# MLP chunks in halves of 256 rows with two inner tiles to a bank, input loaded by batch, and another order of first transfers and constants

## What was changed

The 512-row chunk keeps its place but is computed in two halves `v` of 256 rows (one batch each). In a half, two inner tiles of 256 columns share a bank, so the nine tiles take five banks, and H has an axis for the half. The last chunk of block 2 is dealt as two pieces, one for each half (`SPLIT`). A chunk is able to start when the batches that it names are ready. The input comes in eight loads, one for each batch: that of batch 0 first, the others from SyncE's queue with the preparation of later batches. PT's load is held until the first batch is turned to columns. Some fills of constants go from VectorE to GpSimd. The model of landings, `Wire`, replaces `LANDS`, and some estimated durations and `SLACK` are changed.

```diff
-LANDS = dict(w_back=6.0, w_keep=5.8, g1_in=3.3, g2_in=4.0, x_in=7.5, w_in=5.0, w2_in=6.0, cond_in=5.0, tv_in=3.3)
+SIZES = dict(x_in=295, w_in=442, cond_in=345, w2_in=442, w_back=1400, w_keep=1400, g1_in=147, g2_in=295, tv_in=295, tv_out=295, out=295, v_in=640, wp1_in=350, p_in=74)
 AHEAD = 3
 NEAR = 0.1
+LATE = ("dconsts",)
 TABLES = dict(exps="exp", t_exp="exp", g_exp="exp", gelu="gelu", silu="silu")
-SLACK, BIAS = -0.6, 0.2
+SPLIT = {(2, 3): [(0,), (1,)]}
+SLACK, BIAS = -0.5, 0.2
...
+class Wire:
+
+
+    def __init__(self):
+        self.clock = 0.0
+
+    def land(self, kb, issue):
+        self.clock = max(self.clock, issue + 0.2) + kb / 270
+        return max(self.clock + 1.6, issue + 2.1)
...
-        consts = do(pool, "consts", 8.0, incs=1)
-        xt_ones = do(dve, "xt_ones", 2.5)
-        dconsts = do(dve, "dconsts", 2.0, after=consts)
+        consts = do(pool, "consts", 3.2, incs=1)
+        zeros = do(dve, "zeros", 0.4)
+        xt_ones = do(pool, "xt_ones", 5.5, incs=7)
+        dconsts = do(dve, "dconsts", 4.4, after=consts)
         c_in = do(sp, "c_in", 0.1, incs=16)
-        x_in = [do(act, "x_in", 0.1, incs=16, raises=f"x_in{q}", q=q) for q in range(4)]
-        for t in range(NT):
-            XW[t] = [x_in[t // 4]]
-        silu = do(act, "silu", 0.5, src=c_in, zero=xt_ones)
+
+        def x_load(lane, b):
+            if b < B and not XW[2 * b]:
+                XW[2 * b] = XW[2 * b + 1] = [do(lane, "x_in", 0.45, incs=16, raises=f"x_in{b}", b=b)]
+
+        x_load(act, 0)
+        silu = do(act, "silu", 0.5, src=c_in, zero=zeros)
...
+                x_load(sp, b + 3)
...
+                while any(f is None for f in rE1.free):
+                    yield "wait"
...
-            if b % 2:
-                ms.ready.add((L, b // 2))
+            ms.ready.add((L, b))
...
-        g2_rd, h_rd, hw = [[]], [[]], {}
-
-        def up(L, e, c):
-            done = []
-            xt = [TW[t] for t in range(4 * c, 4 * c + 4)]
+        g2_rd, h_rd, hw = [[]], [[], []], {}
+
+        def up(L, e, c, vs):
             acts, lows = [], []
 
             def activate():
-                m, j, mt = acts.pop(0)
+                v, m, j, mt = acts.pop(0)
                 tables("gelu")
                 gi, _, gf = rG.take()
-                a = do(act, "gelu", 1.02, L=L, m=m, j=j, gi=gi, src=mt, free=[gf, h_rd[0]])
+                a = do(act, "gelu", 1.02 if m < 8 else 0.62, L=L, v=v, m=m, j=j, gi=gi, src=mt, free=[gf, h_rd[v]])
                 rP.free[j] = [a]
-                lows.append((m, gi, a))
+                lows.append((v, m, gi, a))
 
             def low():
-                m, gi, a = lows.pop(0)
-                lane, cost = sooner([a], (pool, 1.3), (dve, 0.7))
-                d = do(lane, "h_lo", cost, raises=f"h_lo_{lane.name}", m=m, gi=gi, src=a, free=h_rd[0])
+                v, m, gi, a = lows.pop(0)
+                lane, cost = sooner([a], (pool, 1.3 if m < 8 else 0.8), (dve, 0.7 if m < 8 else 0.45))
+                d = do(lane, "h_lo", cost, raises=f"h_lo_{lane.name}", v=v, m=m, gi=gi, src=a, free=h_rd[v])
                 rG.free[gi] = [d]
-                done.append([a, d])
+                hw[v].append([a, d])
 
             turns["asks"].add("gelu")
             held = False
-            for m in range(9):
-                if not held and (len(acts) == AHEAD or not taken("gelu")):
-                    yield from hold("gelu")
-                    held = True
-                yield from slot(rP)
-                _, j, pf = rP.take()
-                mt = do(pe, "up_mm", mm_cost(7, 512), m=m, c=c, j=j, w=tok["w1"], x=xt, free=pf)
-                for _ in range(2 if len(acts) > 1 else 1):
-                    if lows:
-                        low()
-                    if acts and held:
-                        activate()
-                acts.append((m, j, mt))
-                yield "free"
+            for v in vs:
+                hw[v] = []
+                xt = [TW[t] for t in (4 * c + 2 * v, 4 * c + 2 * v + 1)]
+                for m in range(0, 9, 2):
+                    if not held and (len(acts) == AHEAD or not taken("gelu")):
+                        yield from hold("gelu")
+                        held = True
+                    yield from slot(rP)
+                    _, j, pf = rP.take()
+                    mt = do(pe, "up_mm", mm_cost(14 if m < 8 else 7, 256), v=v, m=m, c=c, j=j, w=tok["w1"], x=xt, free=pf)
+                    for _ in range(2 if len(acts) > 1 else 1):
+                        if lows:
+                            low()
+                        if acts and held:
+                            activate()
+                    acts.append((v, m, j, mt))
+                    yield "free"
+                for t in (4 * c + 2 * v, 4 * c + 2 * v + 1):
+                    TR[t] = TR[t] + [mt]
             while acts:
                 if lows:
                     low()
@@ -1012,33 +1041,33 @@
                 yield "free"
             low()
             w1_rd[0] = [w1_rd[0], mt] if (1, e) in saved and L == 0 else [mt]
-            for t in range(4 * c, 4 * c + 4):
-                TR[t] = TR[t] + [mt]
-            hw["now"] = done
-
-        def down(L, e, c):
-            ht = hw["now"]
+
+        def down(L, e, c, vs):
             for n in range(4):
-                t = 4 * c + n
+                v, t = n // 2, 4 * c + n
+                if v not in vs:
+                    continue
+                ht = hw[v]
                 yield from slot(rP)
                 _, j, pf = rP.take()
-                for g in range(3):
-                    mt = do(pe, "down_mm", mm_cost(9 + (g == 0), C), g=g, n=n, j=j, h=ht[3 * g:3 * g + 3], w=tok["w2"], free=pf)
+                for g, (a, z) in enumerate(((0, 4), (4, 8), (8, 9))):
+                    mt = do(pe, "down_mm", mm_cost(3 * (z - a) + (g == 0), C), a=a, z=z, n=n, j=j, h=ht[a // 2:(z + 1) // 2], w=tok["w2"], free=pf)
                     if g < 2:
                         yield "free"
                 yield [mt]
                 k, _, tf = rTM.take()
-                v = do(dve, "down_gate", 0.46, L=L, e=e, t=t, n=n, j=j, k=k, src=mt, rows=tok["g2"], free=tf, cw=tok["cw"] if L == 0 else [])
-                rP.free[j] = [v]
-                p = do(pool, "x_add", 0.9, t=t, k=k, src=v, x=XW[t], free=XR[t])
+                y = do(dve, "down_gate", 0.46, L=L, e=e, t=t, n=n, j=j, k=k, src=mt, rows=tok["g2"], free=tf, cw=tok["cw"] if L == 0 else [])
+                rP.free[j] = [y]
+                p = do(pool, "x_add", 0.9, t=t, k=k, src=y, x=XW[t], free=XR[t])
                 rTM.free[k] = [p]
                 XW[t], XR[t] = [p], []
-                if n % 2 and (len(ms.todo) < 2 or ms.todo[1][0::2] != (L, c)):
-                    flags.add(("x", L, t // 2))
+                if n % 2:
+                    h_rd[v] = [mt]
+                    if not any((k, d) == (L, c) and v in some for k, _, d, some in ms.todo[1:]):
+                        flags.add(("x", L, t // 2))
                 yield
-            h_rd[0] = [mt]
             w2_rd[0] = [w2_rd[0], mt] if (2, e) in saved and L == 0 else [mt]
-            g2_rd[0] = [v]
+            g2_rd[0] = [y]
...
+            while ("turned", 0, 0) not in tok:
+                yield "wait"
...
-                            self.todo.append((L, e, c))
+                            for vs in SPLIT.get((L, c), [(0, 1)]):
+                                self.todo.append((L, e, c, vs))
                         order = order[::-1]
                 self.half, self.ready, self.done = 0, set(), set()
                 self.steps = self.side = self.prev = self.now = None
 
             def able(self):
-                return bool(self.todo) and "retired" in flags and (("ada", self.todo[0][0]), 5) in tok and self.todo[0][0::2] in self.ready
+                return bool(self.todo) and "retired" in flags and (("ada", self.todo[0][0]), 5) in tok and all((self.todo[0][0], 2 * self.todo[0][2] + v) in self.ready for v in self.todo[0][3])
...
+        def inner(st):
+            m, z = st["m"], min(st["m"] + 2, 9)
+            hi, lo = (H[:, st["v"], m:z, k, :] for k in range(2))
+            n = 256 * (z - m)
+            return hi, lo, G32[st["gi"]][:, 0:n], n
...
             def up_mm(st):
-                m, c = st["m"], st["c"]
+                at = (2 * st["c"] + st["v"]) * 256
                 q.wait_ge(st["w"], st["x"], st["free"])
-                products(bank(st), [(W1[:, w, m * 128:(m + 1) * 128], XT[:, x, c * 512:(c + 1) * 512]) for x, w in PRODUCTS], st)
+                for k, m in enumerate(range(st["m"], min(st["m"] + 2, 9))):
+                    for i, (x, w) in enumerate(PRODUCTS):
+                        ins = e.matmul(bank(st)[:, 256 * k:256 * k + 256], W1[:, w, m * 128:(m + 1) * 128], XT[:, x, at:at + 256], start=i == 0, stop=i == 6)
+                ins.then_inc(st.sem)
...
+                for m in range(st["a"], st["z"]):
```

(93 more changed lines are left out.)

14 lines of the change are left out of this document (5 added, 9 removed).

## The computation

```python
mod = silu(cond) @ w_ada + b_ada                      # 8 x 6*288, cut into sh1, sc1, g1, sh2, sc2, g2
h = ln(x) * (1 + sc1) + sh1
q, k, v = split(h @ w_qkv + b_qkv)                    # 16 heads of 18
x = x + g1 * ((softmax(q @ k.T / sqrt(18)) @ v) @ w_proj + b_proj)
xn = ln(x) * (1 + sc2) + sh2
# block 0: four experts, top 2 of xn @ w_gate, every expert is computed for every row
# blocks 1 and 2: one MLP; inner width 1152, outer 288
x = x + g2 * sum_e(cw[e] * (gelu(xn @ w1[e] + b1[e]) @ w2[e] + b2[e]))
# last: x turned by expm(skew(silu(cond) @ W.T + b)), a 64 x 64 matrix for each batch, in the span of P
```

## Baseline

| | |
|---|---|
| median of 3 runs | 1450.6 us (1448.38 to 1451.12) |
| the profiled execution's own time | 1447.77 us |
| its span in the profile | 1446.0 us |
| TensorE busy | 1337.2 us, 92% |
| VectorE busy | 902.2 us, 62% |
| ScalarE busy | 788.8 us, 55% |
| GpSimd busy | 419.1 us, 29% |
| mean granted TensorE clock | 0.967 |

### Its profile

One profiled execution on the slowest core, in us unless ns is written; L12 is line 12 of the kernel. 1 busy time (PEld: TensorE's weight loads), 2 busy tenths in 40 slices (PEclk: granted clock), 3 DMA queues, 4 the chain that ended last, 5 costly groups with the idle time before them and its releaser, 6 DMA issues.

```text
span 1446.0 us, 30299 instructions
## 1 busy us (share of the span) xinstructions
PE 1337.2 (92%) x11841; PEld 813.3 (56%) x11841; DVE 902.2 (62%) x1985; ACT 788.8 (55%) x1563; POOL 419.1 (29%) x805
## 2 busy tenths in 40 slices
PE   2777999899999999999999999989999999999978
PEld 1444555556567565665655665546656565555545
DVE  4678776776855655575447564584858755766442
ACT  2466677566754534454435343465655775755622
POOL 1213243242431334323343233221313323231110
PEclk8787999999999999999999999999999999999989
DMA  5114224534212312132212213141000130000000
GB/s 156 46 37 143 75 76 157 153 122 141 80 31 73 73 51 81 25 64 85 81 40 55 77 42 122 58 92 51 1 13 6 30 88 5 22 10 22 14 25 17
DMA packets 76738, 91.80 MB, mean 63 GB/s; under 512 B 38989, under 2 KB 69814, under 8 KB 73270
## 3 DMA queue, kind: packets, MB, share of 16 engines
q1 hardware_dynamic: 74486, 87.52, 20.8%
q10 hardware_dynamic: 2112, 2.36, 0.6%
HBM read 73.22 MB, written 16.38 MB: 62 GB/s over the span
## 4 chain that ended last, share of the span: by engine, by line
PE 79%; DVE 6%; issue 5%; ACT 4%; DMA 3%; SPq 2%; POOL 1%; POOLq 0%; DVEq 0%; ACTq 0%
PE P L1389 33%; PE P L1549 7%; PE P L1550 7%; PE P L1551 7%; PE P L1518 4%; DVE NM L1819 3%; PE P L1509 2%; PE P L1566 2%; PE P L1416 2%; PE P L1485 2%; PE P L1406 2%; PE P L1494 1%; PE P L1546 1%; PE P L1472 1%; PE P L1560 1%
## 5 line engine op out<-in xcount | busy, mean ns | idle before, releaser
L1389 PE MATMUL P<-XT,W 128*128 128x512 f16 x1512 | 350.7, 383 | 7.6 <-DVE XT L1730 4.8
L2246 POOL TENSOR_TENSOR X<-X,TM 128x288 f32<-128x288 f32 x144 | 123.6, 860 | 532.6 <-DVE TM L1894 340.8
L1549 PE MATMUL P<-W,H 128*128 128x288 f16 x864 | 248.3, 287 | 0.4 <-issue 0.3
L1550 PE MATMUL P<-W,H 128*128 128x288 f16 x864 | 248.0, 287 | 0.0
L1551 PE MATMUL P<-W,H 128*128 128x288 f16 x864 | 248.0, 287 | 0.0
L1389 PEld LDWEIGHTS P<-XT,W 128*128 128x128 f16 x1512 | 141.3, 98 | 179.7 <-issue 22.8
L2165 ACT ACTIVATE G<-P 128x512 f32<-128x512 f32 x216 | 128.9, 597 | 140.5 <-PE P L1389 131.0
L2155 ACT ACTIVATE ARENA<-P 128x512 f32<-128x512 f32 x256 | 136.0, 599 | 102.8 <-PE P L1509 102.1
L1819 DVE TENSOR_REDUCE NM<-P 128x2 f16<-128x512 f32 x256 | 159.9, 687 | 11.1 <-PE P L1494 10.5
L1389 PE MATMUL P<-WQ,XT 128*128 128x288 f16 x1008 | 143.9, 295 | 10.2 <-issue 5.3
L1888 DVE TENSOR_TENSOR H<-G,H 128x512 f16<-128x512 f32 x139 | 97.9, 708 | 85.3 <-ACT H L2166 85.2
(11 more groups left out here) (306 smaller groups left out, 2170.2 us busy)
## 6 DMA issues: line engine op xcount, KB each, us to landing
W<-scr_w SPq DMA_DIRECT2D x9, 1440.0 KB, 6.1
W<-scr_w SPq DMA_DIRECT2D x9, 1368.0 KB, 5.8
scr_w<-W SPq DMA_DIRECT2D x4, 1440.0 KB, 5.7
scr_w<-W SPq DMA_DIRECT2D x4, 1368.0 KB, 5.7
STG<-in_L_w SPq DMA_DIRECT2D x8, 576.0 KB, 5.1
STG<-in_L_w SPq DMA_DIRECT2D x9, 432.0 KB, 4.5
STG<-in_L_WT SPq DMA_DIRECT2D x11, 324.0 KB, 4.3
G<-scr_ada SPq DMA_DIRECT2D x24, 144.0 KB, 3.6
```

The lines of the kernel that those rows point to most:

```text
L1389: ins = e.matmul(o, l, r, start=k == 0, stop=k == len(pairs_) - 1)
L1549: e.matmul(o, hi, W2[:, 2 * m, :], start=False, stop=False)
L1550: e.matmul(o, hi, W2[:, 2 * m + 1, :], start=False, stop=False)
L2246: e.tensor_tensor(X[:, t, :], X[:, t, :], TM[st["k"]][:, :], ALU.add).then_inc(st.sem)
```

## On the chip

Run time went down by 1.8%.

The kernel after takes 1423.76 us, the median of 4 runs (1423.26 to 1426.10), against 1450.65 us before, measured beside it. The ratio is 0.9821, 95% interval 0.9804 to 0.9838: 26 us less, where 1441 us had been forecast with 1429 as the lower bound. By the interval that is 1.6 to 2.0% less time.

A forecast was written before the change was run, and what follows sets the result against it. The prediction took TensorE, busy 1337 of 1446 us, as the bound. Its terms gave 1450.6 + 2 - 6 - 4 = 1442.6 us, less perhaps 1 or 2 for finer readiness: 1441 us, range 1429 to 1452.

The forecast's parts named there:

- narrow matmuls: First MLP layer: 1512 matmuls of 512 columns become 3024 of 256, adding 0 to 4 us, taken as 2.
- start: First 20 us: about 2 MB of input leaves the queue ahead of the weights, some 8 us of transfer, taken as 6 saved.
- end: Last chunk no longer waits for both batches; its first half fills idle time between 1380 and 1400 us, saving 4 us.
- finer readiness: Elsewhere in the kernel, halves becoming ready separately gives perhaps 1 or 2 us more.
- The bound of 0: First MLP layer: lowest cost of the added narrow matmuls, if a matmul carries 0 ns beside its columns.
- The danger named: Whole order dealt anew, worse at layer changes, narrow matmuls at 4 us, start's gain lost: some 10 us, 1456 us; slower 0.11.

The follow-up runs named there:

- the MLP part alone: The kernel before with only the MLP change (halves of 256 rows, readiness by batch, last chunk in two pieces), old start and slack: 1464.04 us, ratio 1.0084.

## Review

### Why the prediction missed: the start was sized by the transfers alone

The prediction had the direction right. Its terms (narrow matmuls +2 us, start -6, end -4, and 1 or 2 us for finer readiness) led to 1441 us, with a range from 1429 to 1452 us; the kernel took 1423.8 us, 26 us less than before and below the range.

**The main cause: the start is worth about 18 us, not 6.** With the start of the kernel before put back into the kernel after, and the order of everything else on TensorE held, the kernel took 1441.3 us instead of 1423.8; the ratios to the kernel before are 0.9946 and 0.9821, a difference of 18 us (13 to 23 by the intervals) out of 26. The first QKV product is at 41.2 us there, 24.8 us in the kernel after, 41.9 us in the kernel before. The first product of the MLP comes 17.9 us later than in the kernel after, the end of the span 18.2 us. TensorE's idle time in the first 200 us tells much the same: 57.7, 43.2 and 56.7 us.

**The step that failed.** The term for the start was sized by the transfers alone: about 2 MB less ahead of the weights, 8 us of transfer, cut to 6 because VectorE and the weight splits follow closely. Putting all of the input back at the front costs 2 us at the first QKV product and 4 to 5 us of time. The two larger delays were in rows at hand:

- TensorE's 16.9 us wait for PT was named, but no time was set on it beside the transfers. It was the first instruction of an engine that works in order, and the conditioning product, which needs no PT, stood behind it. Its weights were there earlier: with all of the input at the front but PT not waited for, that product starts at 9.8 us, with the wait at 16.1 us. The QKV product moves along, from 26.8 to 33.3 us.
- TensorE's next wait, 9.5 us for a row of the conditioning product, got no time of its own either; the fills were named only as a reason to keep the 6 us. On VectorE it was 7 us of fills and other constants (22.65 to 29.80 us) between two weight splits. Put back, they move the first QKV product from 33.3 to 41.2 us and the time from 1435.1 to 1441.3 us, which is 12 us by the ratios.

So three delays lay one behind the other on one chain, 2.0, 6.5 and 7.8 us at the first QKV product, and they add up to 16.3 us; at the first product of the MLP they are 3.0, 7.4 and 7.5 us. The prediction priced only the first, which turned out the smallest. How the 18 us of time divide among the three is known less well than their sum. The Trainium skill, page "DMA: Bandwidth & Descriptors", section "Issuing engines are not separate DMA queues", says that transfers started by different engines share the same 16 DMA engines and interleave. The trace agrees: in the kernel before, PT's 72 KB took 10.4 us to land while the input ran from ScalarE's queue, and the conditioning product starts 2.1 us later when the kernel after issues all of its input at once.

The granted clock goes only in part with the start. Over the first 200 us it was 0.85 before and 0.94 after, that is, less of the time at 1.2 instead of 2.4 GHz; between 20 and 40 us it was 0.65, where TensorE was busy 8.1 us, and 1.00 with 16.8 us busy. But with the start put back it was still 0.91 over the first 200 us, and with the new start and only the order dealt anew 0.85. So the order of the work there counts too.

**The narrow matmuls: right in kind, small by half.** Forecast were +2 us, bounded by 0 and 4. Issued as pairs of 256 columns with all else kept, they cost 4.4 us (0.3%, 0.12 to 0.48%). In one stretch 70 matmuls of 256 columns take 7.82 us where 35 of 512 took 7.73 us, 2.6 ns for each one more, or 3.9 us for 1512. The Trainium skill, page "TensorE: Matmul & The Clock Gate", section "Wait — 56ns, not 53.3ns?", gives a fixed cost of about 2.5 ns for each matmul at full clock, which agrees. The bound of 0 came from a run of 512-column matmuls at 244 ns each, set against a clock of 0.87 that was read from stretches beside it; over the run itself the clock was 0.90, at which the columns alone take 237 ns.

**The end: more, and by another way.** Forecast were 4 us from the last chunk's two pieces. TensorE's idle time from 1300 us on fell by 9.6 us, from 21.3 to 11.7. The two pieces have no part in it: with the chunk dealt whole the kernel took 1420.8 us instead of 1423.8 (ratio 0.9776 instead of 0.9821) and was idle for 10.4 us there. What goes with the gain is the halves: all kernels with halves have 10.4 to 11.8 us there, all with wide chunks or with narrow matmuls in the old order 19.2 to 21.4, whatever their start. Counted back 120 us from each kernel's own end, it is 10.4 to 11.8 against 18.6 to 21.0. Each half has its own sources, and the program's sort by readiness puts the first half's two layers ahead of the second's first. The last 21 us, where TensorE idles 6.9 us both before and after, did keep their chain, as was forecast.

**The danger named was real, but did not strike.** The prediction's way to slower was an order dealt anew, for some 10 us. Its 1456 us does not follow from its terms: 10 us above 1450.6 is 1460.6, and either lies outside the range that it gives. Changing one constant of the dealing (SLACK) from -0.5 to -0.6 in the kernel after costs 0.8% (1438.9 us). In a kernel with the new start and the old MLP, together with one added wait that was not tried by itself, it gives 1.0% back (1444.5 to 1433.4 us). The new MLP with the old start is slower than before (1464.0 us), with 14 us more idle time between 200 and 1300 us and 13 us more busy time, of which the narrow matmuls are some 4. So the 8 us that are left beside the start are the sum of the halves' gain at the end, the narrow matmuls' cost, and what the new order and its clock do elsewhere; how much the last is worth is not separated.

### What to carry to other kernels

Look for the first instruction of an engine that works in order: a wait there holds all that follows, so ask what the second instruction needed and when it was there. At a start, follow one product back through every engine and add up the delays in a row; bandwidth is only one of them. Where a program deals its own order, price a part by holding the order and changing only what is issued: a partial undo that deals anew measures the new order too, and one constant of the dealing was worth 11 to 15 us here. Compare busy time along with idle time: the MLP part alone lost more by the first than by the second.

### What the runs showed of the hardware

For two shapes of float32, a fill costs GpSimd what it costs VectorE. The timeline of GpSimd after:

```profile
7.04 1.85 POOL L2258 MEMSET V<- 128x1024 f32 x2
...
9.07 1.05 POOL L2262 MEMSET WP<- 128x1152 f32 x1
```

Two fills of 128x1024 in 1.85 us, and 1.05 us for 128x1152, against 0.91 us each and 1.02 us on VectorE. GpSimd's spans in a profile are rough, so this holds to some per cent at best. GpSimd was otherwise idle there, from 10.9 us, when its fills were over, to 15.0 us.
